# A graph network's last layer taken through to the scatters by packs, two projections' tails moved, and joins without GpSimd's drain

### What is the reference?

```python
# sublayer 2, two layers (h starts as relu(x @ W_in + b_in)), 4 heads
alpha = einsum('ehc,ehc->eh', q[tgt], k[src] + e) / sqrt(C)
a = segment_softmax(alpha, tgt)
out = segment_sum((v[src] + e) * a[..., None], tgt)
beta = sigmoid(concat([out, x_r, out - x_r]) @ Wbeta)     # x_r = h @ Wskip + bskip
h = relu(batchnorm(beta * x_r + (1 - beta) * out)) + h
# sublayer 3, four layers (h starts as x @ Wn + bn), 1 head
for l in range(4):
    Q, K, V = h @ WQ[l] + bQ[l], h @ WK[l] + bK[l], h @ WV[l] + bV[l]
    attn = segment_softmax(sum(Q[dst] * K[src]) * scale, dst)
    h = layernorm(h + segment_sum(attn * V[src], dst) @ WO[l] + bO[l], ln_g[l], ln_b[l])
x = x + h @ Wout + bout
```

### What does the change do?

Every `nc.Block()` becomes `nc.Block(no_gpsimd_drain=True)`. In sublayer 2 the memsets of `acc` and `run_max` go from VectorE, after the projection, to GpSimd, beside it; the other vector operations of `afterwards` become `opening`, run by VectorE at the start of the attention block that follows. In sublayer 3's first projection the memsets and the addition of `bO` to `h` go to GpSimd, the addition by groups. In the last layer the packs no longer multiply by `ln_g` and add `ln_b` on VectorE; ScalarE does it with the copy of the transposed pack, TensorE multiplies by `Wout`, VectorE adds the product to `x`, to which GpSimd has added `bout`, and GpSimd scatters each pack's tiles. The last `project` is gone. One wait on GpSimd's iota is added in the set-up.

```diff
-        with nc.Block() as block:
+        with nc.Block(no_gpsimd_drain=True) as block:
...
+                if clear:
                     @block.gpsimd
                     def _(pool):
+                        clear_sums(pool)
...
                 @block.vector
                 def _(dve):
+                    for do in opening:
+                        vec_op(do())
                     n, before = turns_of(dve)
...
-        clear_sums = (lambda: V.memset(acc[:, :], 0.0),
-                      lambda: V.memset(run_max[:, :, :], UNSET))
+        def clear_sums(pool):
+            pool_did.did(G.memset(acc[:, :], 0.0))
+            pool_did.did(G.memset(run_max[:, :, :], UNSET))
+            pool_did.need(pool, pool_did.n)
...
             project(flat(h_all[:, :, :]), w_in[:, :], b_in[:, :],
                     lambda t: stage[:, bass.ds(t * W2, W2)], W2, table=tables[2 + l], width=W2,
-                    afterwards=clear_sums + (
+                    clear=True)
+            attention(tables[2 + l], W2, HEADS, "weighted",
...
+                      opening=(
                         lambda: V.tensor_tensor(ta[:, :, :], cols2[:, :, 2 * D:3 * D], spread(We, 1, T), ALU.mult),
                         lambda: V.tensor_reduce(qe[:, :, :], heads_of(ta[:, :, :]), X, ALU.add),
...
                         lambda: V.tensor_tensor(tb[:, :, :], skip, spread(col[:, 1, :], 1, T), ALU.mult),
                         lambda: V.tensor_reduce(gate2, tb[:, :, :], X, ALU.add)))
...
-                    for step in afterwards:
-                        vec_op(step())
+                @block.gpsimd
+                def _(pool):
+                    clear_sums(pool)
+                    for g in range(GROUPS):
+                        part = h_all[:, g * GROUP:(g + 1) * GROUP, :]
+                        pool.wait_ge(group_transposed, first_group + g + 1)
+                        pool_did.did(G.tensor_tensor(part, part, spread(v_out[:, 0:D], 1, GROUP), ALU.add))
+                    pool_did.need(pool, pool_did.n)
...
-                    did.need(dve, did.did(V.tensor_tensor(by_tile, by_tile, spread(v_out[:, D:2 * D], 1, t1 - t0), ALU.mult)))
-                    ready.append(did.did(V.tensor_tensor(by_tile, by_tile, spread(v_out[:, 2 * D:3 * D], 1, t1 - t0), ALU.add)))
+                    ready.append(mark)
...
+                def add_layers(g):
+                    nodes = flat(x_all[:, :, :])[:, at(g)]
+                    dve.wait_ge(keys_made, keys_before + g + 1)
+                    pool_did.need(dve, x_ready[g])
+                    V.tensor_tensor(nodes, nodes, ps[:, K_BANK, 0:cols_of(g)], ALU.add).then_inc(rows_out, 1)
...
-                        if not last and behind >= 0:
-                            keep_rows(behind)
+                        if behind >= 0:
+                            (add_layers if last else keep_rows)(behind)
...
+                def outputs(g):
+                    pe.wait_ge(group_turned, turns_before + g + 2)
+                    if g:
+                        pe.wait_ge(rows_out, rows_before + GROUP + g)
+                    for k in range(len(PACKS[g])):
+                        mm = nc.tensor.matmul(ps[:, K_BANK, k * D:(k + 1) * D], h_T(g)[:, k * D:(k + 1) * D], w["Wout"][:, :],
+                                              start=True, stop=True)
+                    mm.then_inc(keys_made, 1)
...
-                    if not last and behind >= 0:
+                    if behind >= 0:
                         turn_layer(behind)
                     if 0 <= here < NPACK:
                         project_out(here)
                     if ahead < NPACK:
                         turn_means(ahead)
-                    if not last and behind >= 0:
+                    if last and behind >= 0:
+                        outputs(behind)
+                    elif behind >= 0:
                         keys(behind)
...
                 if last:
+                    loaded.need(pool, x_loaded)
+                    for g, pack in enumerate(PACKS):
+                        nodes = x_all[:, pack[0]:pack[-1] + 1, :]
+                        pool_did.did(G.tensor_tensor(nodes, nodes, spread(vec["bout"][:, :], 1, len(pack)), ALU.add))
+                    for g, pack in enumerate(PACKS):
+                        pool.wait_ge(rows_out, rows_before + GROUP + g + 1)
+                        for t in pack:
...
+                            scattered.did(G.indirect_dma_start(
+                                out=out, out_offset=bass.IndirectOffsetOnAxis(ap=node_id[0:rows_here, t:t + 1], axis=0),
+                                in_=x_all[0:rows_here, t, :], in_offset=None), 16)
+                    scattered.need(pool, scattered.n)
                     return
...
-        project(flat(h_all[:, :, :]), w["Wout"][:, :], vec["bout"][:, :], a_tile, D, table=out,
-                plus=flat(x_all[:, :, :]), dst=flat(ta[:, :, :]))
```

More of the change, by code:

```diff
@@ L240, in program @@
         transposed, turned, staged_tile = sem("transposed"), sem("turned"), sem("staged_tile")
-        projected, evacuated, group_added = sem("projected"), sem("evacuated"), sem("group_added")
+        projected, evacuated = sem("projected"), sem("evacuated")
         record_stored = [sem(f"record_stored{j}") for j in range(RECORDS)]
@@ L611, in _ @@
                 vec_op(V.tensor_copy(per_tile[:, :, :].rearrange("p k t -> p (k t)"), ps[:, 2, 0:7 * T]))
+                pool_did.need(dve, pool_did.n)
                 vec_op(V.tensor_copy(item_f[:, :], item_i[:, :]))
@@ L857, in _, with project @@
                     sp.sem_inc(sync_go, 1)
[L859 to L867, removed]
+        projections, packs_turned = [0], [0]
+        def project(src, weight, bias, dst_of, cols, table=None, width=0, clear=False):
             base, turns = projections[0] * T, projections[0] * GROUPS + packs_turned[0]
             projections[0] += 1
-            with nc.Block() as block:
+            with nc.Block(no_gpsimd_drain=True) as block:
                 @block.scalar
@@ L930, in _ @@
                                                 ).then_inc(evacuated, 1)
[L931 to L939, removed]
-                        vec_op(step())
-                if table is out:
+                if clear:
                     @block.gpsimd
                     def _(pool):
[L945 to L953, removed]
+                        clear_sums(pool)
+                if table is not None:
                     @block.sync
@@ L1566, in _, with attention @@
                     sp.sem_inc(bias_stored[h], 16)
-        def attention(table, width, heads, kind, loads, att_dst=None):
+        def attention(table, width, heads, kind, loads, att_dst=None, opening=()):
             phase = phase_no[0]
@@ L1981, in program @@
                     lambda t: stage[:, bass.ds(t * W2, W2)], W2, table=tables[2 + l], width=W2,
-                    afterwards=clear_sums + (
+                    clear=True)
+            attention(tables[2 + l], W2, HEADS, "weighted",
+                      into_L2(l + 1) if l + 1 < L2_LAYERS else into_L3(0) + [
+                          (v_out[:, 0:D], a["L3_gnn_bO"][0].partition_broadcast(P))],
+                      opening=(
                         lambda: V.tensor_tensor(ta[:, :, :], cols2[:, :, 2 * D:3 * D], spread(We, 1, T), ALU.mult),
@@ L1990, in program @@
                         lambda: V.tensor_reduce(gate2, tb[:, :, :], X, ALU.add)))
-            attention(tables[2 + l], W2, HEADS, "weighted",
-                      into_L2(l + 1) if l + 1 < L2_LAYERS else into_L3(0) + [
-                          (v_out[:, 0:D], a["L3_gnn_bO"][0].partition_broadcast(P))])
             vector_block(
@@ L2063, in program, with project_dense @@
         late_free, late_summed, late_merged = sem("late_free"), sem("late_summed"), sem("late_merged")
-        def project_dense(l, table, afterwards):
+        def project_dense(l, table):
             first_tile, first_group = l * T, l * GROUPS
@@ L2196, in attend @@
             params_here = params_in.n + 16 * len(loads)
+            x_loaded, x_ready = loaded.n + 16, [pool_did.n + g + 1 for g in range(NPACK)]
             cols_of = lambda g: len(PACKS[g]) * D
@@ L2214, in normalise @@
                     part = flat_h[:, at(g)]
-                    by_tile = h_all[:, t0:t1, :]
                     dve.wait_ge(out_made, base + g + 1)
@@ L2360, in keep_layer @@
                     act.wait_ge(group_transposed, turns_before + g + 1)
-                    if g >= 2:
+                    if g >= 2 and last:
+                        act.wait_ge(keys_made, keys_before + g - 1)
+                    elif g >= 2:
                         act.wait_ge(tile_ready, rows_before + PACKS[g - 1][0])
@@ L2376, in queries @@
                                  bias=b_col[:, 1:2], scale=float(D) ** -0.5).then_inc(queries_out, 1)
+                act.wait_ge(params_in.sem, params_here)
                 if not last:
```

(17 more changed lines are left out.)

### What does the profiler show before the change?

One profiled execution on the slowest core, in us unless ns is written; L12 is line 12 of the kernel. 1 busy time (PEld: TensorE's weight loads), 2 busy tenths in 40 slices (PEclk: granted clock), 3 DMA queues, 4 the chain that ended last, 5 costly groups with the idle time before them and its releaser, 6 DMA issues. The chain is left out here.

```text
span 4833.8 us, 71621 instructions
## 1 busy us (share of the span) xinstructions
PE 1973.8 (41%) x10811; PEld 1617.7 (33%) x10811; DVE 3310.4 (68%) x11450; ACT 1510.3 (31%) x4571; POOL 2841.6 (59%) x2915
## 2 busy tenths in 40 slices
PE   1000000000034444244444334444289788798884
PEld 1000000000024444223333223333257577576674
DVE  6751788888868888766666666666656565565664
ACT  0210333333213333211111011111146566566563
POOL 1465666666247777147777157777057477475673
PEclk9999999999965555565555655555699899899996
DMA  1011333333123444133333133333056366364562
GB/s 40 22 9 28 49 47 47 47 47 45 15 59 89 95 95 95 40 88 104 104 104 104 32 94 104 105 105 102 14 173 188 98 195 172 113 189 122 166 183 49
DMA packets 459267, 432.56 MB, mean 89 GB/s; under 512 B 286355, under 2 KB 363948, under 8 KB 458579
## 3 DMA queue, kind: packets, MB, share of 16 engines
q0 software_dynamic: 117728, 289.15, 25.0%
q1 hardware_dynamic: 341366, 141.77, 12.1%
HBM read 377.67 MB, written 52.93 MB: 89 GB/s over the span
## 5 line engine op out<-in xcount | busy, mean ns | idle before, releaser
L1685 POOL DMA_INDIRECT rows<-table,sources x1344 | 1296.2, 964 | 839.8 <-issue 397.3
L1733 PE MATMUL ps<-pv,ident 128*128 128x136 f32 (+1 forms) x2688 | 712.3, 444 | 1038.7 <-DVE pv L1834 1037.9
L1733 PEld LDWEIGHTS ps<-pv,ident 128*128 128x128 f32 x2688 | 607.9, 324 | 1138.2 <-DVE pv L1834 1137.4
L2577 POOL DMA_INDIRECT rows<-table,sources x768 | 735.8, 958 | 430.1 <-issue 251.4
L1083 POOL DMA_INDIRECT stage<-table,slot x520 | 521.7, 1003 | 281.3 <-issue 152.0
L899 PE MATMUL ps<-ident,htile 128*128 128x128 f32 x150 | 30.0, 348 | 1292.8 <-ACT htile L874 1286.8
L1698 ACT ACTIVATE pv<-dif 128x16 f32<-128x16 f32 x336 | 77.9, 232 | 1390.2 <-DVE dif L1822 1389.9
L899 PEld LDWEIGHTS ps<-ident,htile 128*128 128x128 f32 x150 | 22.8, 180 | 1300.1 <-ACT htile L874 1288.3
L1800 DVE TENSOR_TENSOR prod<-rows,stage 128x512 f32<-128x512 f32 x224 | 155.0, 692 | 365.1 <-issue 249.5
L2595 PE MATMUL ps<-stage,query_now 128*128 128x400 f32 x768 | 302.8, 521 | 92.3 <-ACT query_now L2689 92.3
L2478 DVE TENSOR_TENSOR prod<-rows,stage 128x512 f32<-128x512 f32 x192 | 133.1, 693 | 175.6 <-issue 147.5
(11 more groups left out here) (508 smaller groups left out, 5799.6 us busy)
## 6 DMA issues: line engine op xcount, KB each, us to landing
x_all<-edge_bias SPq DMA_DIRECT2D x192, 400.0 KB
rows<-table,sources POOLq DMA_INDIRECT x2112, 2.8
edge_bias<-stage SPq DMA_DIRECT2D x28, 800.0 KB
table<-stage SPq DMA_DIRECT2D x150, 128.0 KB
sources<-source_ranks SPq DMA_DIRECT2D x528, 2.0 KB
stage<-table,slot POOLq DMA_INDIRECT x520, 2.7
slot<-slots SPq DMA_DIRECT2D x336, 4.0 KB, 1.6
slot<-slots SPq DMA_DIRECT2D x192, 2.0 KB
```

What stands on the lines that cost most here:

```text
L1685: G.indirect_dma_start(out=rows[:, j, r, 0:table.shape[1]], out_offset=None, in_=table, in_offset=bass.IndirectOffsetOnAxis(ap=sources[:, ...
L1733: mm = nc.tensor.matmul(ps[:, j % 2, 0:W], ident[:, :], pv[:, j, r, 0:W], start=(r == 0), stop=(r == RANKS - 1))
L2577: G.indirect_dma_start(out=rows[:, j, r, 0:table.shape[1]], out_offset=None, in_=table, in_offset=bass.IndirectOffsetOnAxis(ap=sources[:, ...
```

### How fast was the old version?

| | us |
|---|---|
| time, median of 3 | 4842.29 (4841.32 to 4845.06) |
| the profiled execution's own time | 4835.66 |
| its span | 4833.8 |
| DVE busy / POOL busy / PE busy | 3310.4 / 2841.6 / 1973.8 |
| gathers of the weighted and the "added" loops, POOL L1685 | 1296.2 (x1344, mean 0.964) |
| last scatters, POOL L949 | 25.4 (x25), 7.3 of idle "issue" between them |
| DVE idle between the last evacuation of a projection and the next vector block (L1969) | 0.32 |
| POOL TENSOR_TENSOR 128x512 (L2412) / MEMSET acc (L2408), mean | 1.159 / 2.934 |

### What happened to the run time?

Run time went down by 1.4%.

The changed kernel takes 4772.24 us (median of 4 runs, 4767.92 to 4773.91) against 4841.81 us for the kernel before in the same comparison (4836.78 to 4845.06): 69.6 us less, ratio 0.9856 with the interval 0.9839 to 0.9873.

A forecast was written before the change was run, and what follows sets the result against it. No single engine was taken to bound the places where the change acts; they are serial stretches. Savings of 28 + 5 + 26 + 4 = 63 us gave a forecast of 4779 us, range 4764 to 4796 us.

The forecast's parts named there:

- The start of the weighted loops and of sublayer 3: Opening work runs beside fetching: 14 us less for each weighted layer, 28 us; dense projection loses memset and addition, 5 us.
- the early start: Weighted loops: first step near 2103, gathers 16 us ahead; in the slower case, chance 0.02, a ring gives it back.
- The tail: End of the last layer: scatters follow pack by pack, not after all packs; end at 4807, 26 us less.
- Packs 6.3 us apart: Last layer: transposes ahead of the next product on TensorE, 5.85 us as in middle layers, 6.3 with lower granted clock.
- The joins: About 65 joins lose a drain, each at most a fraction of the 0.35 us gaps between vector blocks: 4 us.
- What was given back: The forecast sum, 28 + 5 + 26 + 4, holds no term for time lost again in other stages.

### Why was the prediction right, and where its terms were off?

The main cause of the 69.6 us is overlap in two places. Vector work in front of the gather loops now runs beside the fetching: with that alone the kernel took 4800.6 us against 4837.5, 37 us less, 32 of them in the stages that it changed. And the scatters start with the first pack, not after the last: with that alone it took 4816.1, 21 us less. Joins without the drain, alone, took 4827.9, 10 us less. The three add up to 68 us.

1. *The start of the weighted loops and of sublayer 3, predicted 28 + 5 us.* Right. The reasoning was that 15 us of opening work and 12 us of fetching, which stood one after the other, would run side by side once the stores had landed, and that the gathers would be 16 us ahead. The traces give 15.0 + 12.3 + 5.8 us, and the first gather of the first weighted loop starts 16.2 us earlier. It had been open whether the early start is kept through the loop. It is, because the gathers pace the loop from its third step on, before as after, and the last gather is still 15.6 us earlier.

2. *The tail, predicted 26 us.* The sum from the first normalisation to the end was right: 29.3 us in the changed kernel, 26.6 of them with the tail changed alone. Packs 6.3 us apart were forecast from a middle layer's 5.85, and 6.6 were measured. The reason given, that a pack's transposes stand ahead of the next pack's product on TensorE and that the granted clock will be lower, is borne out, but the two were sized wrongly and nearly made up for each other. The 5.85 us had been measured at a granted clock of 1.00, where a pack of the new tail takes only 5.3 us. The lower clock, 0.76, then costs 1.3 us a pack and not the 0.45 allowed. With the product put first, at 1.00, packs came 3.9 to 4.7 us apart, the scatters ran back to back, and in the trace the tail fell to 43.9 us. A term was missing: GpSimd's 8.2 us of additions of `bout` meet VectorE's last item steps, and one product took 4.09 us for 0.69. With the additions cut to one column it took 0.69 again. With the tail changed alone it took 5.21 us, 4.5 us too long, which goes most of the way from the 26.6 us of the stage to the 21.4 us of the whole time; the interval of that time, 14 to 30 us, is wider than this.

3. *The joins, predicted 4 us: mis-sized.* The step that failed was taking the price of a drain from the gaps between vector blocks, 0.35 us, and spreading it over 65 joins. Those gaps do not change: the drain itself took 0.03 us at a join among vector blocks. It took 7.2 us at each of the three joins between the layers of sublayer 3 and 24 us behind the record gathers, where GpSimd had worked right up to the join. Without it those joins are 4 us and 5 us shorter. The trace before shows it: between two layers of sublayer 3, ScalarE stood idle for 7.9 us up to the next query copy, 7.0 of them after the last evacuation had ended. In the traces that is 19 to 20 us, in time 9.7 us alone and, with intervals that overlap, 11 us in the changed kernel.

4. *What was given back, predicted nothing.* About half of the joins' gain did not reach the end. The loop of sublayer 1 took 609 to 612 us in the four profiled kernels without drains and 605 to 607 in the four with them. About 3 of these 4 us are gathers that take longer while VectorE multiplies two tiles in SBUF; why they meet that product more often without drains stays open.

The predicted 63 us and the measured 69.6 are as near each other as they are partly by luck. The openings and the tail were sized well: 33 and 29 us in the traces for 33 and 26 predicted. The joins gave 20 us in the changed kernel's trace for 4 predicted, but 15 us that the prediction had left out were lost again: 6.2 in the loop of sublayer 1, 3.7 in the last item loop and 5 in stages with less than 2 us each.

### What carries over to other kernels?

Work that one engine does alone between a projection and a gather loop can stand at the head of the loop if the gathers need only the table; where the gathers pace the loop, it then ends earlier by what the gathers gain. Price a join where the drained engine was last busy, not at the cheapest joins of the kernel; the drain has rows of its own in the trace, and it costs only what the other engines do not cover. When work is moved to GpSimd, look up what VectorE does in that very stretch: seven additions on an idle GpSimd cost 3.4 us because they fell on the item steps that everything waited for. Before a pace from one stage is used in another, note the granted clock at which it was measured.

### What did the runs show of the hardware?

A VectorE product with both inputs in SBUF, begun while GpSimd ran seven additions back to back, took 4.09, 3.87, 5.21 and 4.16 us in four kernels and 0.69 us without them. The Trainium skill, "SBUF — State Buffer", section "SBUF: two separate sides", says that a VectorE operation with two SBUF inputs and a GpSimd operation that reads SBUF lock each other out, each for a whole instruction. The traces agree that VectorE waits; but one GpSimd addition takes 1.26 us, and the product waited 3.2 to 4.5 us, the length of two and a half to three and a half of them.

It works the other way too. A gather issued inside a 3.49 us VectorE product with both inputs in SBUF took 3.1 to 4.0 us for 0.95 once at each of the two openings in the five kernels that have them. In the changed kernel the product ran from 2095.03 to 2098.52, and the gather from 2096.16 to 2099.33. The gather behind it, issued at 2099.64, then starts 14.0 us ahead of the kernel before, where the first had been 16.2 us ahead. At the last gather of the loop the lead is 15.6 us, so what it cost in the end is not shown. The gathers that began during a sum over one tile took 0.95 us.

The granted clock shows in the packs of the last layer. With the same work in the same order, a pack took 5.3 us at a granted clock of 1.00 (2.4 GHz, the upper of its two levels) in the changed kernel with the drain put back, and 6.6 us at 0.76, between the two levels, in the changed kernel.
